# A transformer block on one core: projections as three float32r products, and score masks from small tiles

## Chip, core and metric

One Trainium2 chip, one of its cores. The metric is the device time of one execution in microseconds (us). All rows of a profile come from one profiled execution.

## What is computed

Eight sequences of 256 tokens, 128 channels, float32. Two layers follow one another, each with a residual and a layer norm after it:

```
x1  = layernorm(x + attention_A(x))          # 16 heads of 8, one shared key and value head, biases
h   = x1 + attention_B(rmsnorm(x1) * g1)      # 16 query heads of 64, 4 key and 4 value heads
out = layernorm(x1 + h + moe(rmsnorm(h) * g2))   # 8 experts, top 2, a capacity per expert
```

Both attentions are causal: a score above the diagonal counts as minus infinity, then softmax over the keys, with the row's maximum subtracted. The change concerns attention B: its projections to queries, keys and values, `x @ [wq wk wv]` with 128 rows of weights and 1024 + 256 + 256 columns, and the mask and maximum that are added to its scores.

## The kernel before, in words

The five engines run their own instruction lists, written out by hand, and wait for each other on semaphores. A step `s` runs from -4 to 7. In each step, a different sequence is in a different stage: stage PA (projections of A) works on sequence s+4, MA (maxima of A) on s+3, SA (scores of A) on s+3, TA (output of A, layer norm) on s+2, PB (projections of B) on s+2, MB (maxima of B) on s+1, SB (scores and values of B) on s, TB (output of B, second norm, router) on s-1. Steps -4 to -2 fill this pipeline, steps 0 to 4 hold all stages, steps 5 to 7 empty it. Steps -3, -2, 6 and 7 have instruction lists of their own (`second_step`, `third_step`, `routing_step`, `last_step`); the expert layer follows step 7.

TensorE writes small results into a ring of four PSUM banks (`ps_r`): `fill` takes the next bank in an order fixed by the list `ORDER` and waits until its earlier user has been emptied (`free`); the engine that reads a bank with its last instruction frees it. Scores have four banks of their own (`ps_st`), two pairs, which both attentions use in turn.

Stage PB of a step: VectorE writes the normed tokens `xn` (`normed`, L1552); TensorE turns them (`turn_x`, L728, bank "bx"); ScalarE copies the turned 128x256 to `xT_b` (`turned_x`, L1973) and frees the bank; TensorE projects (`project`, L1031): for each of two tiles of 128 tokens, three float32 products of 512 columns, banks "p00" to "p12", 48 products in all, each of which the trace shows as two records. VectorE multiplies each with the rotary tables (`rotate`, L1493 to L1497) and frees the bank, GpSimd adds the two halves (`add_rotary`, L611), TensorE turns the result (`turn_qk`, L1040), ScalarE and VectorE split it into a float32r high part and a low part (L2055 to L2059, L1509, L1514).

Stage MB forms all scores once with the high parts (`maxima`, L982 and L986, after a mask product at L720), VectorE reduces them to row maxima (L1375), TensorE turns these (L994), ScalarE negates them into bfloat16 (L1967), and a DMA lays them as one row into partition 0 of `nrow` (`rows_of_max`, L514), whose other 127 partitions hold a copy of the causal mask that GpSimd wrote once (L663).

Stage SB: `scores` (L945) forms the scores again, in three pairs of chunks; a chunk is half of the heads of one 128x128 block of keys and queries (two banks). `CHUNKS` (L65) sets the order: both halves of the first diagonal block, then one half of the off-diagonal block with one of the second diagonal block, then the other halves. For each bank one bfloat16 product of 128 rows (L961) writes mask and negated maximum together, with a stationary matrix that is the identity plus a row of ones (`add_row`) or that row alone (`top_row`). It waits for the exponential of the chunk two before. Then six 64-row float32r products a chunk (L972) add the scores. ScalarE takes the exponential of a chunk (L1958), TensorE multiplies with the values (`values`, L1007) and sums the weights (`weights`, L1020).

Stage SA does the mask of attention A otherwise (`scores_a`, L743): sixteen products of 32x32 tiles, four rows of tiles times four columns of them, lay the mask into four banks (L757), then four products of 25 rows, one row of tiles each, add scores and maxima (L762).

The output projection of B (`project_out`, L877) waits for GpSimd's product of values and inverse sums (L648), which hangs on a chain of DMAs from the step before. In step 7, TensorE turns the expert layer's first slots (L1252), which come from a scatter by GpSimd that starts after the ranks of step 6.

Of the kernel before, what the change touches and what calls it, by code (L numbers as in the profile page):

```python
# [24 lines left out]
F32 = mybir.dt.float32  # L25
F32R = mybir.dt.float32r
# [5 lines left out]
P = 128  # L32
# [3 lines left out]
H = 16  # L36
# [28 lines left out]
CHUNKS = [(DIAG0, 0), (DIAG0, 1), (OFF, 0), (DIAG1, 0), (OFF, 1), (DIAG1, 1)]  # L65
KINDS_A = [DIAG0, OFF, DIAG1]
CHUNKS_A = [(kind, half) for kind in KINDS_A for half in range(2)]
# [21 lines left out]
           NB - 2: [(NB - 2, x) for x in ["bm0", "bm1", "bv0", "bm2", "bm3", "bv1", "sm0", "cnt0", "bm4", "bm5", "bv2"]  # L89
                    + [f"bm{i}" for i in range(6, 12)] + ["nmT", "rk0", "bo0", "bo1", "bv3", "sm1"]],  # L90
# [53 lines left out]
def consts():  # L144
# [42 lines left out]
CB_ID, CB_ADD, CB_QMASK, CB_KMASK, CB_ONES, CB_TRI, CB_TOP = (P * i for i in range(7))  # L187
CB_STRIPS = 7 * P
# [3 lines left out]
E_A, E_B = len(CHUNKS_A), len(CHUNKS)  # L192
# [11 lines left out]
def build(nc, x, Wq, bq, Wk, bk, Wv, bv, Wo, bo, g1, g2, wq, wk, wv, wo, router_w, router_b,  # L204
          w1, w2, w3, cf, cb, out):
    with ExitStack() as ctx:
# [15 lines left out]
        def sem(name):  # L222
# [31 lines left out]
        wqkv = sb("wqkv", [P, (H + 2 * HKV) * DB])  # L254
# [17 lines left out]
        xT_b = sb("xT_b", [P, T])  # L272
# [9 lines left out]
        nrow = sb("nrow", [P, H, T], BF16)  # L282
# [40 lines left out]
        xgT = [xT_a, xT_b]  # L323
# [74 lines left out]
        wb_in = sem("wb_in")  # L398
        w12_in, w3_in = sem("w12_in"), sem("w3_in")
# [73 lines left out]
        def _(sp):  # L473
# [12 lines left out]
            for to, of in ((wqkv[:, 0:H * DB], wq), (wqkv[:, H * DB:QB], wk), (wqkv[:, QB:], wv),  # L486
# [85 lines left out]
        def _(pool):  # L572
# [31 lines left out]

            def add_rotary(s, t):
# [37 lines left out]
            for s in range(FIRST, NB):  # L643
                on, u, m = stages(s), s % 2, s - 1
# [1643 lines left out]
```

## Time and profile before

| what | value |
|---|---|
| median of 3 runs | 528.93 us (528.9 to 529.56) |
| profiled execution | 529.01 us, span of its records 527.2 us |
| granted TensorE clock, mean | 0.964 of full speed |
| TensorE (PE) busy | 459.5 us, 87% |
| TensorE weight loads (PEld) busy | 253.9 us, 48% |
| VectorE (DVE) busy | 367.2 us, 70% |
| ScalarE (ACT) busy | 233.3 us, 44% |
| GpSimd (POOL) busy | 162.6 us, 31% |
| chain that ended last | PE 71%, DVE 17%, ACT 5% |

Time is counted from the start of the span. A line number, as L1031, is that of the kernel before. A busy share is an average over stages of different kinds; the windows and the timeline below show single stages. In a timeline a line merges neighbouring instructions of one kind: its duration runs from the first start to the last end, and since matmuls are pipelined, the distance to the start of the next line is what a group costs.

### The profile page before, as it was taken

How to read it: one execution, taken by the hardware profiler on the slowest of the kernel's cores; microseconds unless marked ns; L12 is line 12 of the kernel's file. 1: busy time of each engine (PE TensorE's matmuls, PEld its weight loads, DVE VectorE, ACT ScalarE, POOL GpSimd, SP SyncE). 2: the span in 40 equal slices, each digit the busy share in tenths (PEclk: the TensorE clock that was granted, in tenths of full speed). 3: DMA queues.
4: the chain of work that ended last, by engine and by line, in shares of the span. 5: the costliest groups of instructions: out<-in, count | busy, mean ns of one | idle time of the engine just before them, and what ended most of it. 6: DMA issues, size and time to landing. Idle time of an engine off the chain costs nothing.

```text
span 527.2 us, 8296 instructions
## 1 busy us (share of the span) xinstructions
PE 459.5 (87%) x2932; PEld 253.9 (48%) x2932; DVE 367.2 (70%) x1006; ACT 233.3 (44%) x448; POOL 162.6 (31%) x204
## 2 busy tenths in 40 slices
PE   3766876999999999999999999989988989889940
PEld 1423434445355645645563646446344636566630
DVE  3535688866877686788669777848974545765785
ACT  1252632565384267427543842654243241444532
POOL 5411040410243132315202430403413555043452
PEclk9989898999999999999999999999999899899985
DMA  6500000000002003000300030030071163023223
GB/s 210 201 2 2 1 2 1 1 1 2 2 19 65 2 3 82 2 2 2 82 2 2 13 71 2 3 81 2 2 218 24 34 163 103 1 61 113 62 72 99
DMA packets 19094, 23.93 MB, mean 45 GB/s; under 512 B 2630, under 2 KB 15374, under 8 KB 18158
## 3 DMA queue, kind: packets, MB, share of 16 engines
q1 hardware_dynamic: 15308, 18.29, 12.8%
q0 software_dynamic: 1648, 4.07, 2.7%
q10 hardware_dynamic: 2098, 1.05, 0.7%
q8 instruction: 24, 0.39, 0.3%
q14 instruction: 16, 0.13, 0.1%
HBM read 16.81 MB, written 6.28 MB: 44 GB/s over the span
## 4 chain that ended last, share of the span: by engine, by line
PE 71%; DVE 17%; ACT 5%; issue 3%; POOL 2%; DMA 1%; ACTq 1%; POOLq 0%; DVEq 0%
PE ps_r L1007 8%; PE ps_r L1031 7%; PE ps_st L972 7%; PE ps_r L720 6%; PE ps_r L877 5%; PE ps_st L1277 5%; PE ps_st L961 4%; PE ps_r L778 4%; PE ps_r L854 4%; PE ps_r L1020 4%; DVE rmax_a L1375 2%; PE ps_r L986 2%; PE ps_r L1297 2%; DVE rmax L1375 2%; ACT pt L1958 2%
## 5 line engine op out<-in xcount | busy, mean ns | idle before, releaser
L611 POOL TENSOR_TENSOR qkr<-qkr,prod 128x512 f32<-128x512 f32 (+1 forms) x48 | 52.3, 1095 | 176.2 <-DVE prod L1497 176.0
L1375 DVE TENSOR_REDUCE rmax_a<-ps_r 128x2 f32<-128x512 f32 (+1 forms) x96 | 63.0, 687 | 49.8 <-PE ps_r L854 49.8
L1375 DVE TENSOR_REDUCE rmax<-ps_r 128x2 f32<-128x512 f32 (+1 forms) x96 | 62.4, 684 | 17.2 <-PE ps_r L986 12.8
L720 PE MATMUL ps_r<-cbt 128*128 128x256 bf16 (+1 forms) x192 | 63.9, 333 | 5.3 <-ACT qbuf L2004 2.8
L1958 ACT ACTIVATE pt<-ps_st 128x1024 f32<-128x1024 f32 x48 | 47.0, 1020 | 35.8 <-PE ps_st L972 35.8
L648 POOL TENSOR_TENSOR oT<-pvb,oT 128x1024 f32<-128x1024 f32 x14 | 32.9, 2372 | 69.9 <-DMA oT<-inv_dram 69.9
L1949 ACT ACTIVATE pt<-ps_st 128x1024 f32<-128x1024 f32 x48 | 46.5, 1023 | 16.1 <-PE ps_st L762 15.9
L2037 ACT ACTIVATE pvb<-ps_r 128x512 f32<-128x512 f32 x32 | 19.0, 597 | 74.4 <-PE ps_r L1007 74.1
L1007 PE MATMUL ps_r<-pt,vb 128*64 128x512 f32 x192 | 48.2, 608 | 2.2 <-ACT pt L1958 2.0
L1031 PE MATMUL ps_r<-wqkv,xT_b 128*128 128x512 f32 x96 | 49.2, 618 | 0.8 <-DVE prod L1497 0.5
L720 PEld LDWEIGHTS ps_r<-cbt 128*128 128x128 bf16 x192 | 19.0, 99 | 53.4 <-issue 38.8
L854 PE MATMUL ps_r<-kq_a 128*128 128x512 f32 x84 | 43.3, 553 | 0.0
L972 PE MATMUL ps_st<-qbuf,kbuf 64*128 64x512 f32 x288 | 39.7, 407 | 0.0
L972 PEld LDWEIGHTS ps_st<-qbuf,kbuf 64*128 64x128 f32 x288 | 25.2, 184 | 14.4 <-issue 10.2
L1494 DVE TENSOR_TENSOR qkr<-ps_r,cft 128x512 f32<-128x512 f32 (+1 forms) x48 | 28.6, 595 | 1.3 <-PE ps_r L1031 1.3
L877 PE MATMUL ps_r<-wob,oT 128*128 128x128 f32 x224 | 28.7, 287 | 0.0
L877 PEld LDWEIGHTS ps_r<-wob,oT 128*128 128x128 f32 x224 | 27.8, 202 | 1.3 <-issue 1.2
L986 PE MATMUL ps_r<-kbuf,qbuf 128*128 128x512 f32 x64 | 27.2, 486 | 0.0
L778 PE MATMUL ps_r<-pt,va 128*32 128x512 f32 x192 | 23.9, 600 | 2.8 <-DVE kbuf L1514 2.0
L961 PE MATMUL ps_st<-nrow,cbt 128*128 128x512 bf16 x96 | 25.5, 387 | 0.1
L1031 PEld LDWEIGHTS ps_r<-wqkv,xT_b 128*128 128x128 f32 x96 | 17.7, 197 | 15.4 <-issue 11.6
L1040 PE MATMUL ps_r<-cft,qkr 128*128 128x128 f32 x160 | 23.1, 279 | 2.2 <-DVE prod L1497 1.1
(245 smaller groups left out, 860.5 us busy)
## 6 DMA issues: line engine op xcount, KB each, us to landing
oT<-inv_dram SPq DMA_DIRECT2D x14, 512.0 KB, 5.8
xs_dram<-pvb SPq DMA_DIRECT2D x1, 2048.0 KB
pt<-in_L_ffn_w SPq DMA_DIRECT2D x2, 1024.0 KB, 7.8
ys_dram<-qkr SPq DMA_DIRECT2D x14, 128.0 KB, 1.8
qkr<-xs_dram POOLq DMA_DIRECT2D x4, 256.0 KB, 3.9
x_all<-in_L_attn_x ACTq DMA_DIRECT2D x1, 896.0 KB, 7.2
pvb<-xs_dram POOLq DMA_DIRECT2D x3, 256.0 KB, 4.3
out<-x_all SPq DMA_DIRECT2D x1, 640.0 KB, 3.8
```

The costliest lines, as they stand in the source:

```text
L611: nc.gpsimd.tensor_tensor(part, part, prod[:, (3 * t + i) % 2, 0:w], ALU.add).then_inc(add_in, 1)
L720: nc.tensor.matmul(o[:, :, P * (i >= 4):], ident_b, qmask.unsqueeze(1).broadcast_to([P, heads, P]), start=True, stop=False, skip_group_che ...
L778: mm = nc.tensor.matmul(o[RG * a:RG * (a + 1), :], va[n % 2][:, kt, :], pt_a(kind)[:, 4 * a:4 * a + 4, :], start=i == 0, stop=i == len(blo ...
L854: nc.tensor.matmul(o, q, k, start=False, stop=True, skip_group_check=True).then_inc(full, 1)
L877: mm = nc.tensor.matmul(o[:, 0:C], of, wob[:, j, :], start=j == 0, stop=j == H // 2 - 1)
L961: nc.tensor.matmul(o[b], top_row if kind == OFF else add_row, nrow[:, G * hk:G * (hk + 1), P * qt:P * (qt + 1)], start=True, stop=False)
L972: mm = nc.tensor.matmul(o[b], k, q, start=False, stop=ql, tile_position=(DB * b, 0))
L1007: mm = nc.tensor.matmul(o[DB * b:DB * (b + 1), :], vb[s % 2][:, kt, hk, :], pt_b(kind)[:, G * hk:G * (hk + 1), :], start=j == 0, stop=j == ...
L1031: nc.tensor.matmul(o, xT_b[:, P * t:P * (t + 1)], wqkv[:, 512 * i:512 * (i + 1)], start=True, stop=True).then_inc(full, 1)
L1375: nc.vector.tensor_reduce(heads_of(i), ps_r[:, b, :].rearrange("p (h k) -> p h k", h=4 if i < 4 else 2), AX.X, ALU.max).then_inc(free[b], 1)
L1949: nc.scalar.activation(pt_a(kind)[:, 8 * half:8 * half + 8, :], ps_st[:, c % 2, :, :].rearrange("p b (h t) -> p (b h) t", h=4), ACT.Exp, s ...
L1958: nc.scalar.activation(pt_b(kind)[:, 8 * half:8 * half + 8, :], ps_st[:, c % 2, :, :].rearrange("p b (h t) -> p (b h) t", h=4), ACT.Exp, s ...
```

## The change

The weights of the projections are split once by GpSimd into a float32r high part `w_hi` and a rest `w_lo`, the turned input into `xb_hi` (ScalarE) and `xb_lo` (VectorE); each float32 product becomes three float32r products, high by high, high by low, low by high. The input's bank is freed by VectorE's subtraction. The masks of attention B are laid by the sixteen 32x32 products of attention A (now `four_banks`), only for the blocks on the diagonal; the negated maxima, one row in each of four partitions, are added by four one-row products. Both halves of a block now stand next to each other, so `scores` takes one block a call and waits for both chunks of the call before. In steps 6 and 7 the third call moves ahead of the values of the second tile. The copy of the mask into `nrow` is dropped. Some buffers change places.

```
 DIAG0, OFF, DIAG1 = 0, 1, 2
-CHUNKS = [(DIAG0, 0), (DIAG0, 1), (OFF, 0), (DIAG1, 0), (OFF, 1), (DIAG1, 1)]
-KINDS_A = [DIAG0, OFF, DIAG1]
-CHUNKS_A = [(kind, half) for kind in KINDS_A for half in range(2)]
+KINDS = [DIAG0, OFF, DIAG1]
+CHUNKS = [(kind, half) for kind in KINDS for half in range(2)]
...
-        wqkv = sb("wqkv", [P, (H + 2 * HKV) * DB])
+        w_hi, w_lo = (sb(name, [P, (H + 2 * HKV) * DB], F32R) for name in ("w_hi", "w_lo"))
...
-        xT_b = sb("xT_b", [P, T])
+        xb_hi, xb_lo = (sb(name, [P, T], F32R) for name in ("xb_hi", "xb_lo"))
...
-                    nc.sync.dma_start(nrow[0:1, :, P * t:P * (t + 1)],
+                    nc.sync.dma_start(nrow[::RG, :, P * t:P * (t + 1)],
                                       negmax[H * t:H * (t + 1), :]).then_inc(n_dma, 16)
...
+            def split_weights():
+
+                pool.wait_ge(wb_in, WB_IN)
+                nc.gpsimd.tensor_copy(w_hi[:, :], w_full).then_inc(w_high, 1)
+                pool.wait_ge(w_high, 1)
+                nc.gpsimd.tensor_tensor(w_lo[:, :], w_full, w_hi[:, :].bitcast(F32),
+                                        ALU.subtract).then_inc(w_split, 1)
...
             for s in range(FIRST, NB):
                 on, u, m = stages(s), s % 2, s - 1
+                if s == FIRST + 2:
+                    split_weights()
...
-                    pool.wait_ge(c_in, C_IN)
-                    nc.gpsimd.tensor_copy(nrow[:, :, :].rearrange("p h (t c) -> p (h t) c", t=NT),
-                                          kmask.unsqueeze(1).broadcast_to([P, H * NT, P])).then_inc(prep, 1)
...
-                u = s % 2
-                chunks = (2 * pair, 2 * pair + 1)
-                banks = [[ps_st[:, c % 2, b, :].rearrange("p (h t) -> p h t", h=G) for b in range(2)] for c in chunks]
-                for c, o in zip(chunks, banks):
-                    kind, half = CHUNKS[c]
-                    kt, qt = BLOCKS[kind]
-                    if c < 2:
-                        pe.wait_ge(probs_a, E_A * min(s + AHEAD["SA"] - 1, NB - 1) + (E_A - 1 + c))
-                    if s or c > 1:
-                        pe.wait_ge(probs_b, E_B * s + (c - 1))
-                    for b in range(2):
-                        hk = 2 * half + b
-                        nc.tensor.matmul(o[b], top_row if kind == OFF else add_row,
-                                         nrow[:, G * hk:G * (hk + 1), P * qt:P * (qt + 1)], start=True, stop=False)
...
+                u, kind = s % 2, KINDS[pair]
+                kt, qt = BLOCKS[kind]
+                if pair == 0:
+                    pe.wait_ge(probs_a, E_A * (min(s + AHEAD["SA"] - 1, NB - 1) + 1))
+                if s or pair:
+                    pe.wait_ge(probs_b, E_B * s + 2 * pair)
+                kk, qq = slice(P * kt, P * (kt + 1)), slice(P * qt, P * (qt + 1))
+                o = four_banks(kind)
+                for hk in range(HKV):
+                    nc.tensor.matmul(o[hk], ones_b[RG * hk:RG * hk + 1, :], nrow[RG * hk:RG * hk + 1, :, qq],
+                                     start=kind == OFF, stop=False, tile_position=(RG * hk, 0))
+                for half in range(2):
                     for kl, ql in ((False, False), (True, False), (False, True)):
...
                 o = fill(s, f"bv{i}")
-                pe.wait_ge(probs_b, s * E_B + (1, 2, 4, NCH)[i])
+                pe.wait_ge(probs_b, s * E_B + (1, 2, NCH - 1, NCH)[i])
...
                     o = fill(s, f"p{t}{i}")
-                    nc.tensor.matmul(o, xT_b[:, P * t:P * (t + 1)], wqkv[:, 512 * i:512 * (i + 1)],
-                                     start=True, stop=True).then_inc(full, 1)
+                    for x, w in ((xb_hi, w_hi), (xb_hi, w_lo), (xb_lo, w_hi)):
+                        mm = nc.tensor.matmul(o, x[:, P * t:P * (t + 1)], w[:, 512 * i:512 * (i + 1)],
+                                              start=x is xb_hi and w is w_hi, stop=x is xb_lo)
+                    mm.then_inc(full, 1)
...
                 form_maxima_a(s + 1, 0, 4)
+                pe.wait_ge(w_split, 1)
                 project(s, 0, 0, 3)
...
                 maxima(s, 4, 6)
+                scores(s, 2)
+                maxima(s, 6, 8)
                 values(s, 2)
-                scores(s, 2)
-                maxima(s, 6, 12)
+                maxima(s, 8, 12)
...
                 scores(s, 1)
+                scores(s, 2)
                 values(s, 2)
-                scores(s, 2)
                 turn_slots(0, *GROUPS[0])
...
+            def split_x(s):
+
+                b = RING.bank(s, "bx")
+                dve.wait_ge(xb_in, s + AHEAD["PB"] + 1)
+                nc.vector.tensor_tensor(xb_lo[:, :], ps_r[:, b, 0:T], xb_hi[:, :].bitcast(F32), ALU.subtract) \
+                    .then_inc(free[b], 1)
...
                 normed(n, x1)
+                split_x(s)
                 maxima_a(s + 1, 0, 4)
...
                     residual(s, m)
+                if "PB" in on:
+                    split_x(s)
+                if "TB" in on:
                     mean_square(y, root_t, chain_t, CHAIN_B * m, var_t)
...
+            def turned_xb(s):
+
+                b = filled(act, s, "bx")
+                nc.scalar.activation(xb_hi[:, :], ps_r[:, b, 0:T], ACT.Copy).then_inc(xb_in, 1)
...
                 exp(s, 3)
-                take_values(s, 2)
                 exp(s, 4)
                 exp(s, 5)
+                take_values(s, 2)
```

The last hunk is ScalarE's list in steps 6 and 7. The function that both attentions now call is the loop over 32x32 tiles that stood in `scores_a`:

```
+            def four_banks(kind):
+
                 o = [ps_st[:, a // 2, a % 2, :].rearrange("p (h t) -> p h t", h=4) for a in range(4)]
                 for j in range(4) if kind != OFF else ():
                     for a in range(4):
...
                         nc.tensor.matmul(o[a][RG * j:RG * (j + 1)], ident_b[strip, strip],
                                          kmask_strips[strip, j, :].unsqueeze(1).broadcast_to([RG, 4, P]),
                                          start=True, stop=False, tile_position=(RG * a, RG * j))
+                return o
```

## Rows read from the trace of the kernel before

**Rows 1.** Windows, step 3: us, busy by engine (x instructions), granted clock, DMA share, GB/s.

```profile
252.00:301.00 49.00, 48.73 (x333) 26.66 (x332) 37.34 (x99) 25.78 (x51) 14.21 (x16) 1.00 0.11 24
```

**Rows 2.** Timeline, step -2: start, duration, engine, line, operation, tiles, shape, count, [idle before].

```profile
60.59 0.40 ACT L1973 ACTIVATE xT_b<-ps_r 128x256 f32<-128x256 f32 x1
...
63.18 0.69 DVE L1494 TENSOR_TENSOR qkr<-ps_r,cft 128x512 f32<-128x512 f32 x1 [0.26 <-PE ps_r L1031]
...
73.58 2.49 DVE L1375 TENSOR_REDUCE rmax_a<-ps_r 128x2 f32<-128x512 f32 x4
...
76.21 0.27 PE L865 MATMUL ps_r<-cft,rmax_a 128*16 128x128 f32 x1 [1.59 <-DVE rmax_a L1375]
```

**Rows 3.** Timeline of TensorE, step 3: two projections and what follows them.

```profile
286.83 1.88 PE L1031 MATMUL ps_r<-wqkv,xT_b 128*128 128x512 f32 x4
288.54 0.27 PE L994 MATMUL ps_r<-cft,rmax 128*32 128x128 f32 x1
```

**Rows 4.** Timeline of TensorE, step 3: mask, float32r product of the maxima, next mask.

```profile
257.28 0.39 PE L720 MATMUL ps_r<-cbt 128*128 128x512 bf16 x1
257.32 0.58 PE L854 MATMUL ps_r<-kq_a 128*128 128x512 f32 x1
257.74 0.39 PE L720 MATMUL ps_r<-cbt 128*128 128x512 bf16 x1
```

**Rows 5.** Timeline of TensorE, step 3: masks and score products of one pair.

```profile
262.39 1.04 PE L961 MATMUL ps_st<-nrow,cbt 128*128 128x512 bf16 x4
263.36 1.65 PE L972 MATMUL ps_st<-qbuf,kbuf 64*128 64x512 f32 x12
264.94 0.28 PE L720 MATMUL ps_r<-cbt 128*128 128x256 bf16 x1
```

**Rows 6.** Timeline of TensorE, step 3: attention A's masks and its score products.

```profile
279.06 0.43 PE L757 MATMUL ps_st<-cbt 32*32 32x512 bf16 x16
279.42 0.51 PE L762 MATMUL ps_st<-kq_a 25*128 25x512 f32 x4
279.86 0.28 PE L720 MATMUL ps_r<-cbt 128*128 128x256 bf16 x1
```

**Rows 7.** Timelines of ScalarE and VectorE, step 3, around the turned input.

```profile
273.38 0.38 ACT L1973 ACTIVATE xT_b<-ps_r 128x256 f32<-128x256 f32 x1 [2.96 <-PE ps_r L728]
...
276.04 0.69 DVE L1375 TENSOR_REDUCE rmax_a<-ps_r 128x2 f32<-128x512 f32 x1 [0.84 <-PE ps_r L854]
...
291.35 0.42 DVE L1493 COPY qkr<-ps_r 128x256 f32<-128x256 f32 x1 [0.84 <-PE ps_r L1031]
```

**Rows 8.** GpSimd: its largest products (busy, mean ns), and its first rotary add.

```profile
L648 POOL TENSOR_TENSOR oT<-pvb,oT 128x1024 f32<-128x1024 f32 x14 | 32.9, 2372 | 69.9 <-DMA oT<-inv_dram 69.9
...
64.62 1.28 POOL L611 TENSOR_TENSOR qkr<-qkr,prod 128x512 f32<-128x512 f32 x1 [15.24 <-DVE prod L1497]
```

**Rows 9.** Timeline of VectorE, step -1: the first rotation.

```profile
92.73 0.69 DVE L1494 TENSOR_TENSOR qkr<-ps_r,cft 128x512 f32<-128x512 f32 x1 [1.01 <-PE ps_r L1031]
```

**Rows 10.** Timelines of GpSimd and TensorE, step 5: the product ahead of the output projection.

```profile
357.29 4.72 POOL L648 TENSOR_TENSOR oT<-pvb,oT 128x1024 f32<-128x1024 f32 x2 [14.87 <-DMA oT<-inv_dram]
...
362.52 3.84 PE L877 MATMUL ps_r<-wob,oT 128*128 128x128 f32 x32
```

**Rows 11.** Timelines of TensorE and ScalarE, step 6: second pair, and the turned maxima.

```profile
395.79 1.49 PE L961 MATMUL ps_st<-nrow,cbt 128*128 128x512 bf16 x4
397.21 1.66 PE L972 MATMUL ps_st<-qbuf,kbuf 64*128 64x512 f32 x12
...
398.21 1.94 ACT L1958 ACTIVATE pt<-ps_st 128x1024 f32<-128x1024 f32 x2 [2.49 <-PE ps_st L972]
...
409.10 0.27 PE L994 MATMUL ps_r<-cft,rmax 128*32 128x128 f32 x1 [1.97 <-DVE rmax L1375]
```

**Rows 12.** Timeline of TensorE, step 7: second pair's masks, and the second sums of weights.

```profile
426.26 1.04 PE L961 MATMUL ps_st<-nrow,cbt 128*128 128x512 bf16 x4
...
436.15 3.65 PE L940 MATMUL ps_r<-pt,cft 128*64 128x512 f32 x16 [0.97 <-ACT pt L1958]
```

More of the change, by code:

```diff
@@ L88 @@
            + [(FIRST + 2, x) for x in ["ax", "qkv"] + AM[8:] + ["nm1"]],
-           NB - 2: [(NB - 2, x) for x in ["bm0", "bm1", "bv0", "bm2", "bm3", "bv1", "sm0", "cnt0", "bm4", "bm5", "bv2"]
-                    + [f"bm{i}" for i in range(6, 12)] + ["nmT", "rk0", "bo0", "bo1", "bv3", "sm1"]],
+           NB - 2: [(NB - 2, x) for x in ["bm0", "bm1", "bv0", "bm2", "bm3", "bv1", "sm0", "cnt0", "bm4", "bm5", "bm6", "bm7", "bv2"]
+                    + [f"bm{i}" for i in range(8, 12)] + ["nmT", "rk0", "bo0", "bo1", "bv3", "sm1"]],
            NB - 1: [(NB - 2, "xfT"), (NB - 1, "bv0"), (NB - 2, "lg"), (NB - 1, "bv1"), (NB - 1, "ws00"), (NB - 1, "ws01"),
@@ L186 @@
 CF = CF_PLACES + sum(COUNT)
-CB_ID, CB_ADD, CB_QMASK, CB_KMASK, CB_ONES, CB_TRI, CB_TOP = (P * i for i in range(7))
-CB_STRIPS = 7 * P
+CB_ID, CB_QMASK, CB_ONES, CB_TRI = (P * i for i in range(4))
+CB_STRIPS = 4 * P
 CB = CB_STRIPS + 4 * P
@@ L191 @@
 CHAIN_A, CHAIN_B = 2 * NT + 4 + NT, 2 + 4
[L192 removed]
+E_A, E_B = NCH, NCH
 NROW = 3 * DA
@@ L330, in build @@
         oT = sb("oT", [P, HKV // 2, NT, G, P])
-        flat_w = wqkv[:, :]
         oT_last = [[x.rearrange("p (g c) -> p g c", g=G) for x in y]
-                   for y in ((flat_w[:, 0:512], flat_w[:, 512:1024]), (flat_w[:, 1024:1536], pvs[:, 1, :]))]
+                   for y in ((prod[:, 0, :], prod[:, 1, :]), (pvs[:, 0, :], pvs[:, 1, :]))]
         y = sb("y", [P, NT, C])
@@ L398, in build @@
         wb_in = sem("wb_in")
+        w_high, w_split = sem("w_high"), sem("w_split")
+        xb_in = sem("xb_in")
         w12_in, w3_in = sem("w12_in"), sem("w3_in")
@@ L485, in _ @@
             nc.sync.dma_start(woa[:, :], Wo).then_inc(wo_in, 16)
-            for to, of in ((wqkv[:, 0:H * DB], wq), (wqkv[:, H * DB:QB], wk), (wqkv[:, QB:], wv),
+            for to, of in ((w_full[:, 0:H * DB], wq), (w_full[:, H * DB:QB], wk), (w_full[:, QB:], wv),
                            (rw[:, :], router_w),
@@ L759, in scores_a @@
                                          start=True, stop=False, tile_position=(RG * a, RG * j))
+                return o
+            def scores_a(s, c):
+                n = s + AHEAD["SA"]
+                kind = KINDS[c]
+                kt, qt = BLOCKS[kind]
+                if n or c:
+                    pe.wait_ge(probs_a, E_A * n + 2 * c)
+                if c == 0 and s >= 0:
+                    pe.wait_ge(probs_b, E_B * (s + 1))
+                pe.wait_ge(r_dma[qt], 16 * (n + 1))
+                o = four_banks(kind)
                 for a in range(4):
@@ L911, in counts @@
                     first = max(lo, i + 1)
-                    mm = nc.tensor.matmul(o[:, :, first - lo:, :], cbt[:, CB_ONES:CB_ONES + P],
+                    mm = nc.tensor.matmul(o[:, :, first - lo:, :], ones_b,
                                           oh_b[:, 0:2, i, :].unsqueeze(2).broadcast_to([P, 2, hi - first, E]),
@@ L971, in scores @@
                             q = (qlo if ql else qhi)[u][rows, half::2, qq]
-                            mm = nc.tensor.matmul(o[b], k, q, start=False, stop=ql, tile_position=(DB * b, 0))
+                            mm = nc.tensor.matmul(o[2 * half + b], k, q, start=False, stop=ql,
+                                                  tile_position=(DB * b, 0))
                     mm.then_inc(sc_b, 1)
@@ L1946, in exp_a @@
                 n = s + AHEAD["SA"]
-                kind, half = CHUNKS_A[c]
+                kind, half = CHUNKS[c]
                 act.wait_ge(sc_a, n * E_A + c + 1)
```

43 lines of the change are left out of this document (13 added, 30 removed).

## The prediction

> **What bounds the kernel now.** I read the busy time by stage first. In a middle stage of 49.00 us TensorE is busy for 48.73 at a granted clock of 1.00, VectorE for 37.34 [rows 1]. The program runs five such steps (0 to 4); in them what TensorE no longer does leaves the time, until VectorE runs dry of slack. At both ends it is otherwise: in the third step (-2) TensorE waits 1.59 us for VectorE's maxima [rows 2], and in steps 6 and 7 score pairs wait for ScalarE's exponentials. So I price the parts on TensorE's own timeline and then ask in each stage whether the gain survives.
>
> The profiled execution took 529.01 us (span 527.2), 0.08 above the median 528.93; the sum is made against it. A measurement of this kernel can tell about 0.2% (1.06 us) from no change.
>
> **The projections.** Two whole float32 projections of 512 columns stand back to back between 286.83 and 288.54: four records, 0.855 us a projection, 0.214 for one pass of 512 columns [rows 3]. A float32r product of that size (the maxima) with the bfloat16 mask ahead of it takes 0.46 for both, start to start [rows 4], so about 0.23 each: it is one pass, not four. Three products come to 3 x 0.214 = 0.64 at least and 0.69 at most; I take 0.66, as three of one type in a row are nearer to the row of four records. Gain 0.195 a projection, 1.17 a step of six. There are 48 of them, in steps -2 to 5.
>
> **The masks and strips.** Now each of three score pairs of a step issues four 128-row mask products, 0.97 us to the first score product; the twelve score products after them take 1.58 and stay [rows 5]. The change puts sixteen 32x32 products (the pairs on the diagonal) and four one-row strips there. The first attention already does the former: sixteen in 0.36, from 279.06 to 279.42; and its four 25-row products, one in each bank, take 0.44 [rows 6]. The strips are bounded below by one pass, 0.21, and above by these 0.44, which they resemble in tile shape and banks; they are bfloat16 and a mode change is part of the 0.44, so I take 0.40, near the upper end. A diagonal pair then costs 0.76 for 0.97 (gain 0.21), the off-diagonal one 0.40 (gain 0.57): 0.21 + 0.21 + 0.57 = 0.99 a step.
>
> The 0.44 against one pass of 0.21 shows 0.23 beyond the stream where the array goes from one tile shape to another. The Trainium skill, "TensorEngine Tiling (Array Packing)", section Key Properties, says that changing the tiling mode, not merely the tile, drains TensorE. That speaks against this change, which passes through one more shape in an off-diagonal pair and two more in a diagonal one; by it a drain would come on top, and the first rival prices that.
>
> **The added wait.** The bank of the turned input is now emptied by VectorE's subtraction, behind ScalarE's copy, so two engines stand in line for it. The subtraction is 128x256 out of PSUM; the nearest row is a copy of that size, 0.42 [rows 7]. In a middle step ScalarE's copy ends at 273.76, VectorE would split until about 274.3, and behind it stand the mean square and two maxima; but VectorE idles 0.84 before the second of these, at 276.04 [rows 7], so 0.42 fits. If this cover were gone, 0.42 a step would go to the banks TensorE fills next. Further on, VectorE works almost without pause through the rotations, so I take 0.1 a step off for TensorE arriving early at a bank. A score pair now waits for both exponentials of the pair before it, where each bank's masks waited for their own; in a middle step four or more maxima lie between two pairs and hide it. Middle step: 1.17 + 0.99 - 0.1 = 2.06, five of them **10.3**.
>
> **Step -2.** There the split stands ahead of the first four maxima, and ScalarE's copy ends only at 60.99 (60.59 + 0.40), behind two exponentials. VectorE waits, splits until 61.45, then reduces four maxima at 0.61 (four in 2.49), and starts the rotations at 63.9 instead of 63.18. From there to the transpose that waits for the last maximum VectorE has no slack [rows 2]. So faster projections give nothing and **0.7 is lost**. GpSimd's split of the weights is hidden: two passes over 1536 columns, at 2.37 for 1024 columns some 3.5 us each, 7.0 together, in a gap of 15.24 us that ends with the first rotary add [rows 8]; without that cover up to 7 us would stand before the projections. The mask fill of the rows that GpSimd no longer does, the shorter table and the maxima written to four partitions instead of one cost or give nothing: VectorE or ScalarE ends the waits near them, not a DMA.
>
> **Step -1.** VectorE waits 1.01 for the first projection here [rows 9], room for the split, and three passes are fewer than four whatever the clock. I take 1.0 of the 1.2: **-1.0**.
>
> **Step 5.** Scores save time ahead of the output projection, but that needs GpSimd's product, which ends at 362.01 (357.29 + 4.72) while TensorE starts at 362.52 [rows 10]; only 0.45 can be used and TensorE will newly wait there. Later VectorE's rotations bound it, and I count 0.3 of the projections: **-0.75**.
>
> **Step 6.** The first pair gives 0.2. From the second on the order changes. Now: masks at 395.79, score products 1.42 later, exponentials 1.0 after these (1.94 for two), and the transposed maxima at 409.10, 13.31 after the masks [rows 11]. New, counted from the masks' start: strips to 0.5 (the clock is low, 1.42 for 0.97), exponentials from 1.5 to 3.45, third pair from 3.5 to 5.85, two maxima, values once the fifth exponential ends (6.3) from 6.6 to 8.5, four maxima, whose reductions end at 11.45; transposes at 11.6. Gain 1.7 to 1.8. ScalarE's copy of these values moves behind both exponentials of the third pair; it ends at about 9.1, and its bank is wanted again by the last of the four maxima at 9.5. Together **-2.0**.
>
> **Step 7.** The first pair gains nothing, as the transposes behind it wait for the second norm. From the second pair's masks (426.26) to the second sums of weights (436.15) it is 9.89 now [rows 12]. New, counted in the same way: exponentials 1.4 to 3.35, third pair 3.4 to 5.75, fifth exponential done at 6.2, values 6.25 to 8.1, slots to 8.45, and the sums wait for nothing: **-1.4**. The slots' first load must have landed by 8.1; it hangs on step 6 and moves with it by 1.8 only, so a few tenths of a new wait are possible.
>
> Sum: 0.7 - 1.0 - 10.3 - 0.75 - 2.0 - 1.4 = -14.75; 529.0 - 14.75 = **514.3 us**.
>
> **Rivals.**
>
> *Shape changes cost more.* Each pair pays another 0.23, so a strip stage costs 0.67: a diagonal pair loses 0.06, the other gains 0.30, 0.18 a step for 0.99. Five steps lose 4.05 of the gain, steps 6 and 7 about 0.9: 519.2. For it: the 0.23 just shown. Against: 16 tiles in 0.36 include a change too, and leave only 0.15 for it. This is the rule of the tiling page (Trainium skill) taken at its worst.
>
> *VectorE becomes the bound in the middle steps.* The projections sit among maxima and rotations; if VectorE's run there is already as long as TensorE's, 1.07 a step (5.35) and half of step -1 are not seen: 520.1. For it: steps -2 and 5. Against: 37.34 busy of 49.00 [rows 1] and the idle 0.84.
>
> *Strips and products run at the stream's rate.* With 0.21 a strip stage and 0.64 a projection a middle step gives 1.56 + 1.28 - 0.1 = 2.74: 3.4 more, and about 0.8 in the late steps: 510.1.
>
> *A split product streams twice,* as a float32 record does (0.427): 1.28 a projection, 0.43 more than now, 2.56 a step less 0.99. Middle steps +7.8, steps -2, -1 and 5 together +2.7, steps 6 and 7 -3.4: 536.1, slower. It decides from 0.34 a product on, where a middle step gains nothing. Against: 0.46 for mask and product. That the compiler turns the three products back into float32 ones is the same case, worse.
>
> **Numbers.** Forecast 0.60, drains 0.10, VectorE 0.12, stream's rate 0.13, slower 0.05. The forecast's own range is 511.5 to 517.5; with the next cases 509.5 to 520.5, which leaves out the slow case and some tails. All cases but the last are faster by more than 0.2%: faster 0.93, within 0.2% 0.02 for mishaps that add up, slower 0.05.
>
> **What would show it.** 144 float32r records at the projections' line, three in about 0.66; sixteen strip products in 0.36 and four in 0.35 to 0.44 before the second attention's scores; a middle step about 2.1 shorter; VectorE's rotations in step -2 starting 0.7 later; a wait of about 0.7 for GpSimd in step 5; the third score pair ahead of the values in steps 6 and 7. Wrong if the granted clock falls in the middle steps, if TensorE there waits more than 0.5 a step for VectorE, or if a product takes over 0.25.

## The result: faster, by a little over half of the forecast

| what | before | after |
|---|---|---|
| median | 528.91 us of 4 runs (528.59 to 529.56) | 521.0 us of 4 runs (520.61 to 523.07) |
| profiled execution, span | 529.01, 527.2 | 520.61, 518.8 |
| granted TensorE clock, mean | 0.964 | 0.965 |
| TensorE, VectorE, GpSimd busy | 459.5, 367.2, 162.6 us | 444.8, 371.3, 165.0 us |
| chain that ended last | PE 71%, DVE 17%, ACT 5%, DMA 1% | PE 61%, DVE 20%, ACT 6%, DMA 5% |

The ratio is 0.986, 95% interval 0.983 to 0.989: faster, 0.5 us above the whole range (to 520.5) and 3.5 us above the forecast's own (to 517.5). TensorE is busy 14.7 us less, about what the forecast took off the end (14.75), but the span lost only 8.4. The chain says where the rest went: VectorE and the DMAs hold larger shares of it than before. Two of the six runs of the version called split earlier below (524.6 and 525.34 us) were in a slower state of the chip, so its figures are those of its other four.

To place it, the span is cut at operations that both kernels have: VectorE's cast of attention A's keys at the end of step -1, and its reciprocal of the sums at the start of steps 1 to 7.

| stage | forecast | before, us | after, us | difference |
|---|---|---|---|---|
| to the end of step -1 | -0.3 | 105.90 | 106.87 | +0.97 |
| steps 0 to 4 | -10.3 | 240.57 | 234.38 | -6.19 |
| step 5 | -0.75 | 40.41 | 39.77 | -0.64 |
| step 6 | -2.0 | 34.86 | 30.21 | -4.65 |
| step 7, experts, end | -1.4 | 105.46 | 107.57 | +2.11 |

The five middle steps gain 1.86, 1.70, -0.04, 1.15 and 1.52. Windows of two of them, steps 2 and 3, in the changed kernel, to be read beside [rows 1] (us, busy by engine, granted clock, DMA share, GB/s):

```profile
201.00:249.40 48.40, 46.74 (x368) 26.81 (x366) 38.71 (x97) 25.18 (x49) 14.22 (x16) 1.00 0.11 24
...
249.40:296.60 47.20, 46.66 (x368) 26.79 (x366) 37.52 (x97) 25.05 (x49) 14.22 (x16) 1.00 0.11 25
```

The clock stays full, and TensorE has 46.7 us of work in each. What it lacks is work to do at once: without any it was 0.27 us of the window before, and is 1.66 in step 2 and 0.54 in step 3.

**The sizes.** TensorE's timeline in step 3: masks and strips (beside [rows 5, 6]), then projections (beside [rows 3]).

```profile
259.22 0.58 PE L984 MATMUL ps_r<-kbuf,qbuf 128*128 128x256 f32 x2
259.74 0.40 PE L965 MATMUL ps_st<-nrow,cbt 1*128 1x512 bf16 x4
260.06 1.65 PE L973 MATMUL ps_st<-qbuf,kbuf 64*128 64x512 f32 x12
...
263.17 0.43 PE L751 MATMUL ps_st<-cbt 32*32 32x512 bf16 x16
263.54 0.39 PE L965 MATMUL ps_st<-nrow,cbt 1*128 1x512 bf16 x4
263.87 1.66 PE L973 MATMUL ps_st<-qbuf,kbuf 64*128 64x512 f32 x12
...
273.65 0.39 PE L1034 MATMUL ps_r<-w_hi,xb_hi 128*128 128x512 f32 x1
273.88 0.40 PE L1034 MATMUL ps_r<-w_lo,xb_hi 128*128 128x512 f32 x1
274.11 0.39 PE L1034 MATMUL ps_r<-w_hi,xb_lo 128*128 128x512 f32 x1
274.34 0.28 PE L722 MATMUL ps_r<-cbt 128*128 128x256 bf16 x1
...
279.74 0.50 PE L1034 MATMUL ps_r<-w_hi,xb_hi 128*128 128x512 f32 x1
280.08 0.40 PE L1034 MATMUL ps_r<-w_lo,xb_hi 128*128 128x512 f32 x1
```

Start to start, four strips take 0.32 to 0.33 and sixteen masks 0.37. A product of a projection takes 0.23, so 0.69 for three; the first one behind a float32 transpose takes 0.34 (279.74 to 280.08). The six projections of the step together take 4.49 where they took 5.39: 0.90 saved, not 1.17.

**The wait that took step 2.** Timelines of GpSimd, VectorE and TensorE in step 2:

```profile
210.88 4.71 POOL L653 TENSOR_TENSOR oT<-pvb,oT 128x1024 f32<-128x1024 f32 x2 [11.92 <-DMA oT<-inv_dram]
...
211.41 1.26 DVE L1379 TENSOR_REDUCE rmax<-ps_r 128x4 f32<-128x512 f32 x2
212.58 0.69 DVE L1341 TENSOR_TENSOR root_a_a<-root_a_r 128x4 f32<-128x4 f32 x1
213.31 2.30 DVE L1343 TENSOR_TENSOR root_a_a<-root_a_a,root_a_v 128x4 f32<-128x4 f32 x1
215.64 0.17 DVE L1345 TENSOR_SCALAR root_a_a<-root_a_a 128x4 f32<-128x4 f32 x1
...
217.47 1.28 DVE L1379 TENSOR_REDUCE rmax<-ps_r 128x2 f32<-128x512 f32 x2
...
218.21 0.28 PE L872 MATMUL ps_r<-cft,rmax_a 128*16 128x128 f32 x1 [1.09 <-DVE rmax L1379]
218.81 2.05 PE L884 MATMUL ps_r<-wob,oT 128*128 128x128 f32 x16 [0.32 <-DVE rmax L1379]
```

Two multiplications of 128x4 on VectorE, 0.15 and 0.16 us in step 0 of the same trace, where GpSimd has no such product, take 0.69 and 2.30, and the second ends at 215.61, 0.02 behind GpSimd's product (210.88 + 4.71). Behind them stand the rest of the layer norm, xn, and only then the maxima of bm4 and bm5, whose banks TensorE needs next: it waits 1.09 and 0.32. The chain of waits has the same two operations:

```profile
212.67 0.62 DVE root_a_a L1341
...
213.31 2.31 DVE root_a_a L1343
...
217.56 1.21 DVE rmax L1379 x2
218.81 2.05 PE ps_r L884 x16
```

In the kernel before, the first of these operations was held as well (timeline of VectorE, step 2), but TensorE, with longer masks ahead of it, came later and did not wait there:

```profile
215.36 1.35 DVE L1337 TENSOR_TENSOR root_a_a<-root_a_r 128x4 f32<-128x4 f32 x1
```

GpSimd's product itself also ended later in this step: 15.94 us after the reciprocal that opens it, where it was 14.45 before, as the load ahead of it landed later. Why that load was later isn't shown.

**The ends.** Step -2 (beside [rows 2]), timelines of VectorE and TensorE; then the windows around it and in step 7 (columns as above).

```profile
60.95 0.42 DVE L1481 TENSOR_TENSOR xb_lo<-ps_r,xb_hi 128x256 fp32r<-128x256 f32 x1 [2.80 <-ACT xb_hi L2038]
...
61.43 0.39 PE L722 MATMUL ps_r<-cbt 128*128 128x512 bf16 x1 [1.41 <-DVE xb_lo L1481]
...
69.37 0.63 PE L1034 MATMUL ps_r<-w_lo,xb_hi 128*128 128x512 f32 x1
69.79 0.63 PE L1034 MATMUL ps_r<-w_hi,xb_lo 128*128 128x512 f32 x1
...
77.78 0.27 PE L872 MATMUL ps_r<-cft,rmax_a 128*16 128x128 f32 x1 [1.59 <-DVE rmax_a L1379]
```

```profile
68.00:74.00 6.00, 5.60 (x23) 3.24 (x26) 5.38 (x13) 0.27 (x1) 2.55 (x3) 0.72 0.01 1
...
420.00:424.00 4.00, 3.85 (x18) 1.53 (x16) 0.00 (x0) 2.05 (x2) 1.50 (x2) 0.58 0.10 27
```

TensorE waits 1.41 for a bank that VectorE's subtraction frees late, then 0.28 and 0.84 for two more, and then runs at the 1.2 GHz level for part of the second tile: 0.42 us a product (69.37 to 69.79) instead of 0.23. VectorE idles 0.43 for these products and 0.72 for the maxima behind them, and the transposed maxima come 1.57 us later than before (77.78 for 76.21).

In step 7 another chain now ends last, that of the token slots (start, us, what):

```profile
413.06 3.47 DMA xs_dram<-x_all,sidx
...
416.79 5.12 DMA xs_dram<-x_all,sidx
...
422.50 3.30 DMA qkr<-xs_dram
...
425.85 0.44 PE ps_r L1256 x2
...
426.55 3.62 PE ps_r L947 x15
```

Scatter, load, transpose: TensorE waits 1.08 for the load, and the sums behind it start 11.05 after the second strips (415.50), where it was 9.89 [rows 12].

### The profile page after: what moved, and what is told of

Its sections match the earlier page's. It is cut to its first block, busy times and chain, and to the rows that moved or that the text cites. A ratio compares the mean times of both kernels' runs of the same rounds, so it can differ in the third digit from the quotient of the medians.

```text
span 518.8 us, 8905 instructions
## 1 busy us (share of the span) xinstructions
PE 444.8 (86%) x3236; PEld 257.7 (50%) x3236; DVE 371.3 (72%) x1014; ACT 233.0 (45%) x448; POOL 165.0 (32%) x205
## 4 chain that ended last, share of the span: by engine, by line
PE 61%; DVE 20%; ACT 6%; DMA 5%; issue 5%; POOL 2%; ACTq 1%; POOLq 0%; DVEq 0%
PE ps_r L1009 7%; PE ps_r L1034 6%; PE ps_r L722 5%; PE ps_st L1281 5%; PE ps_st L973 4%; PE ps_r L884 4%; PE ps_r L785 4%; PE ps_r L861 3%; PE ps_r L1022 3%; DMA xs_dram<-x_all,sidx 3%; DVE rmax_a L1379 3%; DVE rmax L1379 2%; PE ps_r L1301 2%; DVE qbuf L1520 2%; PE ps_r L988 2%
## 5 line engine op out<-in xcount | busy, mean ns | idle before, releaser
L1964 ACT ACTIVATE pt<-ps_st 128x1024 f32<-128x1024 f32 x48 | 46.6, 1024 | 15.7 <-PE ps_st L769 15.5
L1009 PE MATMUL ps_r<-pt,vb 128*64 128x512 f32 x192 | 49.4, 621 | 0.3 <-ACT pt L1973 0.2
L861 PE MATMUL ps_r<-kq_a 128*128 128x512 f32 x84 | 42.0, 536 | 0.0
L884 PE MATMUL ps_r<-wob,oT 128*128 128x128 f32 x224 | 27.4, 278 | 0.7 <-DVE rmax L1379 0.6
L884 PEld LDWEIGHTS ps_r<-wob,oT 128*128 128x128 f32 x224 | 26.2, 192 | 2.5 <-issue 1.3
L1520 DVE TENSOR_TENSOR qbuf<-ps_r,qbuf 128x512 fp32r<-128x512 f32 x32 | 20.6, 685 | 5.8 <-ACT qbuf L2075 5.8
L1034 PE MATMUL ps_r<-w_hi,xb_hi 128*128 128x512 f32 x48 | 21.7, 452 | 1.7 <-DVE prod L1508 0.9
L623 POOL DMA_INDIRECT xs_dram<-x_all,sidx x14 | 13.8, 988 | 28.5 <-DVE sidx L1794 15.8
```

The lines of the kernel that those rows point to most:

```text
L861: nc.tensor.matmul(o, q, k, start=False, stop=True, skip_group_check=True).then_inc(full, 1)
L884: mm = nc.tensor.matmul(o[:, 0:C], of, wob[:, j, :], start=j == 0, stop=j == H // 2 - 1)
L1009: mm = nc.tensor.matmul(o[DB * b:DB * (b + 1), :], vb[s % 2][:, kt, hk, :], pt_b(kind)[:, G * hk:G * (hk + 1), :], start=j == 0, stop=j == ...
L1034: mm = nc.tensor.matmul(o, x[:, P * t:P * (t + 1)], w[:, 512 * i:512 * (i + 1)], start=x is xb_hi and w is w_hi, stop=x is xb_lo)
L1964: nc.scalar.activation(pt_a(kind)[:, 8 * half:8 * half + 8, :], ps_st[:, c % 2, :, :].rearrange("p b (h t) -> p (b h) t", h=4), ACT.Exp, s ...
```

## The experiments

Steps in us, and the gain against before in brackets, from one profiled execution each; "rest" is step 7 and what follows. Masks alone to split earlier ran on one chip (before: 528.67, 17 runs), the last four on another (before: 528.74, 11 runs). The ratios are not exactly the quotients of the medians. Step 0 is counted from the cast at the end of step -1. In all ten traces the granted clock stays full from 100 to 379 us, so the middle steps can be compared from single executions; what lies around them cannot, as the low stretches of the clock differ there.

| kernel | step 0 | 1 | 2 | 3 | 4 | rest | median (range), ratio to before, interval |
|---|---|---|---|---|---|---|---|
| before | 47.86 | 48.48 | 48.37 | 48.36 | 47.50 | 105.46 | |
| after | 46.00 (1.86) | 46.78 (1.70) | 48.41 (-0.04) | 47.21 (1.15) | 45.98 (1.52) | 107.57 | 521.0 (520.6 to 523.1), 0.986, 0.983 to 0.989 |
| masks alone | 46.93 (0.93) | 47.71 (0.77) | 48.32 (0.05) | 47.82 (0.54) | 47.15 (0.35) | 104.84 | 522.58 (521.1 to 525.5), 0.990, 0.986 to 0.993 |
| old mask cost | 46.94 (0.92) | 47.64 (0.84) | 47.58 (0.79) | 47.57 (0.79) | 46.71 (0.79) | 107.04 | 524.64 (522.8 to 528.3), 0.994, 0.991 to 0.996 |
| maxima first | 47.11 (0.75) | 46.75 (1.73) | 46.67 (1.70) | 46.67 (1.69) | 45.79 (1.71) | 105.78 | 522.02 (517.9 to 524.6), 0.989, 0.985 to 0.993 |
| split earlier | 46.04 (1.82) | 46.75 (1.73) | 47.99 (0.38) | 46.93 (1.43) | 46.69 (0.81) | 105.41 | 517.63 (516.1 to 522.3), 0.982, 0.976 to 0.988 |
| after, again | 46.03 (1.83) | 47.25 (1.23) | 47.98 (0.39) | 46.85 (1.51) | 46.66 (0.84) | 105.99 | 521.99 (520.8 to 524.5), 0.988, 0.985 to 0.990 |
| half GpSimd product | 46.01 (1.85) | 46.75 (1.73) | 46.68 (1.69) | 46.66 (1.70) | 45.80 (1.70) | 105.29 | 518.11 (516.9 to 519.9), 0.979, 0.978 to 0.981 |
| both orders | 46.01 (1.85) | 46.73 (1.75) | 46.66 (1.71) | 46.65 (1.71) | 45.81 (1.69) | 108.87 | 519.69 (517.8 to 521.5), 0.982, 0.979 to 0.985 |
| slots later | 46.03 (1.83) | 46.72 (1.76) | 46.67 (1.70) | 46.67 (1.69) | 45.82 (1.68) | 105.03 | 516.18 (514.0 to 520.0), 0.979, 0.976 to 0.982 |

**Masks alone.** One part taken out: the projections are the float32 ones of before, without any split.

```
-  for x, w in ((xb_hi, w_hi), (xb_hi, w_lo), (xb_lo, w_hi)):
-      mm = nc.tensor.matmul(o, x[...], w[...], start=x is xb_hi and w is w_hi, stop=x is xb_lo)
+  nc.tensor.matmul(o, xT_b[...], wqkv[...], start=True, stop=True).then_inc(full, 1)
```

> The changed kernel with the float32 projections of before (one product of about 0.85 us per tile, no split of weights or input); masks, strips and the new order of steps 6 and 7 stay. Theory A (TensorE's saved time is real, but in the middle steps the input normalisation on VectorE ends last once both parts are in): the masks save about 0.91 us in each of six steps and the end of step 6 gains about 3 us, so 522.5 to 524 us, a gain of 5 to 6.5 of the 7.9; with the gain of the projections alone the two parts sum to more than 7.9. Rival (each part gives its own share plainly): the projections save 0.90 in each of five steps and lose 1 us at steps -2 and -1, 3.5 us in all, so this kernel stands at 524.5 us, and the two parts sum to 7.9.

**Old mask cost.** The other part taken out (GpSimd clears `nrow` once, ahead of the first maxima).

```
-  o = four_banks(kind)
+  o = [ps_st[:, a // 2, a % 2, :].rearrange("p (h t) -> p h t", h=4) for a in range(4)]
   for hk in range(HKV):
-      nc.tensor.matmul(o[hk], ones_b[...], nrow[RG * hk:RG * hk + 1, :, qq], start=kind == OFF, ...)
+      nc.tensor.matmul(o[hk], ident_b, nrow[:, :, qq], start=True, stop=False)
```

> The changed kernel with one 128-row product of 512 columns per bank in place of the 32x32 products and the strips, the cost of the masks before (0.24 us each, 0.97 for four); it leaves out the second attention's causal masks and puts the row maximum on one key row only. Theory A: the projections' part alone gives 2.5 to 4 us, so 525 to 526.5 us, and with the masks' part the two sum to more than 7.9. Rival (plain shares): 524.5 us minus what the new order of step 6 gives, about 523, with the masks' part making up the rest to 7.9 exactly.

Measured: 6.1 us and 4.0 us against before on that chip, together 10.1; the changed kernel has 6.75 (528.74 less 521.99) to 7.9. Both stand near what theory A gave, the second a little under its band (524.64 for 525 to 526.5). That the two sum to more doesn't decide for it, though: both versions keep the new order of step 6, so the sum counts its gain twice (step 6 gains 3.4 and 3.0 in their traces). The steps tell more. Over the five middle steps the parts gain 2.6 and 4.1, together 6.8, where both at once gain 6.2, and 5.8 in the second trace (after, again); the largest difference is in step 2, 0.84 for -0.04 and 0.39. The projections alone give 0.79 to 0.92 in every middle step; the masks alone give 0.93 in step 0 and 0.05 in step 2. The masks' saving falls ahead of the maxima that TensorE waits for, most of the projections' behind them.

**Maxima first.** In VectorE's list of a middle step:

```
   maxima(s, 2, 4)
+  maxima(s, 4, 6)
+  own_maxima_a(s, 4, 6)
   layernorm_a(s)
   normed(n, x1_all[:, NT * n:NT * (n + 1), :])
-  maxima(s, 4, 6)
-  own_maxima_a(s, 4, 7)
+  own_maxima_a(s, 6, 7)
```

> In the middle steps VectorE takes the maxima of banks bm4, bm5, am4, am5 ahead of the first layer norm's Newton step and xn, instead of behind them. Theory A (the Newton operations are held until GpSimd's product of 4.71 us ends, and with them the banks that TensorE turns on): the waits ahead of the turned maxima and the output projection (1.09 and 0.32 us in step 2, 0.29 in step 3) go, 1.5 to 3 us over the middle steps, so 518 to 519.5 us; the Newton operations take 0.16 us each wherever they start after GpSimd's product has ended. Rival B (VectorE's sum of work sets the length of a step): the waits only move to the next bank, within 0.5 us of the changed kernel's 521.0. Rival C (xn becomes late instead): TensorE waits at the turned input, slower by 0.5 to 2 us.

Timelines of VectorE and TensorE, step 2, then TensorE in step 0:

```profile
217.00 0.15 DVE L1341 TENSOR_TENSOR root_a_a<-root_a_r 128x4 f32<-128x4 f32 x1
217.18 0.16 DVE L1343 TENSOR_TENSOR root_a_a<-root_a_a,root_a_v 128x4 f32<-128x4 f32 x1
...
217.85 0.28 PE L872 MATMUL ps_r<-cft,rmax_a 128*16 128x128 f32 x1
217.97 1.95 PE L884 MATMUL ps_r<-wob,oT 128*128 128x128 f32 x16
...
129.06 0.44 PE L730 MATMUL ps_r<-cft,xn 128*128 128x128 f32 x2 [0.87 <-DVE xn L1563]
```

The operations take 0.15 and 0.16, no wait is left ahead of the turned maxima and the output projection, and steps 1 to 4 gain 1.69 to 1.73 each. In step 0, where GpSimd has no such product, rival C holds instead: xn is late, TensorE waits 0.87 for it, and the step gains 0.75 for 1.86. The profiled execution is 517.91, just under what theory A gave (518 to 519.5) and 2.7 us under the changed kernel's; the median of six runs (522.02) shows no gain: see the last section on the spread.

**Split earlier.** In ScalarE's list of step -2:

```
+  turned_xb(s)
   exp_a(s, 2)
   exp_a(s, 3)
-  turned_xb(s)
```

> In the third step (step -2) ScalarE takes the input's rounded part ahead of the two exponentials of the first attention, not behind them. Theory A (the 1.41 us wait of TensorE at the fourth maxima bank, and the fall of the granted clock behind it, came from the split input landing behind 1.94 us of exponentials): the rounded part lands about 1.5 us earlier, the step ends about 1.5 us earlier, the second tile's products stay at 0.23 us, and the whole is 519.3 to 520 us. Rival (the exponentials, 0.41 us later, or VectorE's maxima then end last): a gain under 0.4 us, 520.6 to 521.2.

Timelines of VectorE and TensorE, and the window, in step -2:

```profile
61.56 0.42 DVE L1481 TENSOR_TENSOR xb_lo<-ps_r,xb_hi 128x256 fp32r<-128x256 f32 x1 [0.97 <-ACT xb_hi L2038]
...
69.83 0.40 PE L1034 MATMUL ps_r<-w_lo,xb_hi 128*128 128x512 f32 x1
70.07 0.39 PE L1034 MATMUL ps_r<-w_hi,xb_lo 128*128 128x512 f32 x1
...
77.05 0.27 PE L872 MATMUL ps_r<-cft,rmax_a 128*16 128x128 f32 x1 [1.61 <-DVE rmax_a L1379]
```

```profile
68.00:74.00 6.00, 5.30 (x30) 2.53 (x30) 5.79 (x14) 0.48 (x2) 2.99 (x4) 1.00 0.00 1
```

VectorE's wait is 0.97 for 2.80, TensorE's wait of 1.41 is gone, the products stay at 0.23 and the clock at 1.00. In this execution xn came 2.4 us later than before, for what lies ahead of it, and still step -1 ends 0.59 us earlier than before, where the changed kernel ended it 0.97 later: 1.56 won. That this is theory A's number is partly chance. The late xn stands against it; for it stands that the clock has no low stretch here between 58 us and step 0, where before and the changed kernel have two each. From the turned xn to the transposed maxima alone, the step takes 17.93 us before (58.28 to 76.21), 19.57 in the changed kernel (58.21 to 77.78), 18.25 in its second trace (60.33 to 78.58), where TensorE waits for the bank too (1.30) but the clock stays full, and 16.40 here (60.65 to 77.05). So the order is worth about 1.8 in this step, and the low stretch cost about 1.3. The two later versions with this order also end step -1 earlier than before (by 1.32 and 0.87), all others with the split end it later (by 0.2 to 3.9). The profiled execution is 517.48; the interval (0.976 to 0.988) touches that of the changed kernel, so the runs don't settle the gain.

**After, again.** The changed kernel once more, beside the next three.

> The changed kernel itself once more. If falls of the granted clock behind TensorE's waits (each some 4 us at the 1.2 GHz level) differ from one execution to the next, its runs spread by several us (519 to 525) and a higher mean clock goes with a lower time; if it is steady, all stand within 1 us of 521.0.

Six runs from 520.76 to 524.49: a spread, as the first theory says. The order is only rough: mean clocks of 0.968, 0.965, 0.959, 0.96, 0.953 and 0.954 stand with 521.09, 521.82, 520.76, 523.02, 522.15 and 524.49.

**Half GpSimd product.** GpSimd's list: `for k in range(1)` for `for k in range(HKV // 2)`.

> GpSimd forms only the first half of the product of values and reciprocal sums (2.37 us in place of 4.71), nothing else changes; the second half of the heads stays undivided. Theory A (VectorE's Newton operations are held by that product): the operations of the first layer norm take 0.16 us each in steps 2 and 3 (not 0.69 and 2.30, and 1.64), xn and the maxima behind it come 1.6 to 3 us earlier in those steps, TensorE's waits of 1.09, 0.32 and 0.29 us go, and the steps 1 to 4 shorten by about 1.7 us each against the kernel before; 518 to 519.5 us in executions without further clock falls. Rival B (the operations wait for ScalarE's roots or a bank instead): they stay as long, and steps 2 and 3 gain 0 and 1.2 us as in the changed kernel.

Timelines of GpSimd, VectorE and TensorE, step 2:

```profile
211.95 2.36 POOL L653 TENSOR_TENSOR oT<-pvb,oT 128x1024 f32<-128x1024 f32 x1 [10.11 <-DMA oT<-inv_dram]
...
215.48 0.15 DVE L1341 TENSOR_TENSOR root_a_a<-root_a_r 128x4 f32<-128x4 f32 x1
215.67 0.16 DVE L1343 TENSOR_TENSOR root_a_a<-root_a_a,root_a_v 128x4 f32<-128x4 f32 x1
...
219.94 0.28 PE L872 MATMUL ps_r<-cft,rmax_a 128*16 128x128 f32 x1
```

VectorE's list is the changed kernel's; only GpSimd's product is shorter, and ends (214.31) before VectorE is there. The operations take 0.15 and 0.16, the waits are gone, steps 1 to 4 gain 1.69 to 1.73; the median, 518.11, lies in theory A's band. That is the cause of the middle steps' loss, shown from the other side.

The traces show it a third way. Counted from the reciprocal that opens a step, GpSimd's product ends at 14.13, 15.94, 14.55 and 14.19 us in steps 1 to 4 of the changed kernel, and these steps gain 1.70, -0.04, 1.15 and 1.52. Its second trace (after, again) has ends of 14.58, 15.53, 14.21 and 14.85, split earlier 14.00, 15.53, 14.28 and 14.91. In all twelve, end and gain add up to between 15.7 and 15.9: every tenth of a us by which the product ends later is a tenth lost.

**Both orders**, the reorder of VectorE in steps 1 to 4 only.

> The two reorders together: the rounded part ahead of the exponentials in the third step, and VectorE's maxima ahead of the layer norm in steps 1 to 4 only. Theory A: step -2 and -1 gain the 1.5 us of the first, steps 1 to 4 gain 1.7 us each, so that the step 4 ends 9 us earlier than in the kernel before (5.2 in the changed kernel) and the whole takes 516 to 517.5 us. Rival (what the middle steps gain is waited for again in steps 5 to 7, where GpSimd's chain of DMAs sets the pace): 518.5 to 520.

**Slots later.** As both orders, and in step 7:

```
-  turn_slots(0, *GROUPS[0])
-  find_experts(0)
   wide_weights(s, 1)
+  turn_slots(0, *GROUPS[0])
+  find_experts(0)
```

> As c1, and in step 7 TensorE turns the first token slots behind the second sums of the weights instead of ahead of them, as their load ended last there (a wait of 1.08 us in the changed kernel). Theory A (the loaded slots end last in step 7): the wait goes and the end comes 0.5 to 1.2 us earlier than c1. Rival (VectorE's chain of reciprocals and products behind the sums ends last anyway, or the load lands as late for the first expert product): within 0.4 us of c1.

In both, the five middle steps gain 1.68 to 1.85 each, and step 4 ends 10.0 and 9.5 us earlier than before (5.2 in the changed kernel): theory A up to there. The first then gives some back: 519.69, within its rival's band; its profiled execution has the clock at the low level in step 6 and twice from 424 on. The second is the fastest version here, 516.18; its interval lies below that of the changed kernel on the same chip, but touches that of both orders alone, so what the slots' move adds isn't settled by the medians. By the trace (TensorE and GpSimd, step 7) it is little:

```profile
411.34 0.40 PE L965 MATMUL ps_st<-nrow,cbt 1*128 1x512 bf16 x4
...
419.27 3.63 PE L947 MATMUL ps_r<-pt,cft 128*64 128x512 f32 x16
422.83 0.44 PE L1256 MATMUL ps_r<-cft,qkr 128*128 128x128 f32 x2
...
421.57 4.69 POOL L653 TENSOR_TENSOR oT<-pvb,oT 128x1024 f32<-128x1024 f32 x2
...
426.41 1.80 PE L884 MATMUL ps_r<-wob,oT 128*128 128x128 f32 x14 [1.27 <-POOL oT L653]
```

The sums now start 7.93 after the second strips, 1.96 less than before, and nothing waits for the load. But GpSimd's product, which stands behind the scatters and the load in its queue, ends at 426.26 and the output projection waits 1.27 for it. Step 7 and what follows take 105.03 us, 0.4 less than before.

## Why the prediction missed

*The middle steps, -10.3: wrong, and the main miss* (-6.19). Two errors. The term of 2.06 a step was too large: with the wait taken away, by either experiment, a step gains 1.70 (8.7 in five with half the GpSimd product or with both orders). The projections give 0.79 to 0.92 when alone, not 1.17, as three products take 0.69 and more behind a change of kind, not 0.66; the masks give 0.93, not 0.99 (strips 0.32 for 0.40, but about 0.1 more where the shapes change). That is 1.6 us. The other 2.5 us are the step "in them what TensorE no longer does leaves the time": in steps 2 to 4 a new wait takes it. The prediction had named the sign, a wait of TensorE for VectorE of more than 0.5 a step; in step 2 it is 1.41 (1.09 and 0.32). The second rival came near the number (520.1) with VectorE, yet not by its reason: VectorE is busy 38 of 48 us, and it is the order of its list, held by GpSimd, that ends last. The windows of busy time that I argued from can't show that.

*Shape changes.* Entering the strips takes 0.52 from the last product's start (259.22 to 259.74), where a mask of the maxima follows a product after 0.42 [rows 4]; the sixteen masks are entered at a like price (0.41 for 0.33), so nothing like 0.23 a pair. The Trainium skill, "TensorEngine Tiling (Array Packing)", section Key Properties, says that a change of the tiling mode drains TensorE; the rows agree in sign, at about 0.1 us. The rival falls, as do those of the stream's rate (a strip group is 0.32, not 0.21) and of products that stream twice (0.23).

*Step -2, +0.7, and step -1, -1.0: wrong in size, +0.97 together.* The copy behind two exponentials was seen, and VectorE's rotations did start later, by 0.5 (63.68 for 63.18). What was left out is TensorE: it waited for the same bank, its clock fell, and the second tile's products became the late ones. The size isn't the price of the split alone: with the clock's low stretches elsewhere, the same kernel stood at +2.24 here (after, again), and masks alone, without any split, at +1.77. The split of the weights was hidden, as forecast (1.47 + 3.45 us from 49.28 on, the first projection at 62.12).

*Step 5, -0.75: the size held* (-0.64), partly by luck. In this trace the forecast wait for GpSimd's product doesn't come; TensorE waits 0.54 for ScalarE's exponentials (354.44) and later for VectorE's rotations, and with half the product the step gains no more than 0.70. In split earlier that wait is there (0.55 at 355.81), and the step gains 0.13.

*Step 6, -2.0: too small* (-4.65). The order gave what was worked out: from the strips at 388.77 to the transposed maxima at 400.25 it is 11.48 us, 11.6 in the forecast. The rest is the clock, which I had taken as it stood in one trace: before, TensorE ran slowly in the sums of weights and masks from 393.22 on and in the output projection of this step (5.38 us, from 409.54 to 414.92); now that projection takes 3.74 at the full clock (400.69 to 404.43). The other traces bear it out: with the new masks and no low stretch in step 6 it gains 4.2 to 4.65 (four versions), with one 3.5 and 3.4 (half the product, masks alone), with a longer one 2.2 (both orders).

*Step 7, -1.4: wrong.* TensorE's own order is worth more than that (9.89 to 7.93 when it is let), but the load that I set aside as "a few tenths" ends last: TensorE gets the slots 21.91 us after the first scatter (403.94 to 425.85), and 21.0 to 21.7 after it in the seven other traces where it waits for them. Before, it came to them 21.94 after the first scatter (412.80 to 434.75) and didn't wait. Where the load doesn't end last, in slots later, GpSimd's product does. In the profiled execution the clock fell there as well (0.58 from 420 to 424), and again at 444. Without any fall (split earlier) the rest takes 105.41, as before, where the clock fell once there (at 454).

The profiled execution of slots later, the fastest of its six (513.99), reaches the forecast's 15 us by chance: less in the middle, more in step 6. By the medians slots later gains 12.6.

## What to carry on

Before a saving on the bounding engine is counted over a whole step, mark in its timeline which wait it runs into next: what is saved ahead of a slot that another engine frees on its own clock (here the masks, ahead of two maxima) is lost, what is saved behind it (the projections) stays. In an engine's list written by hand, put what frees banks ahead of a chain that may be held, such as small operations on SBUF beside a long GpSimd operation. And a stage whose own chain is DMAs keeps its length when the engines beside it get faster.

## What the runs showed of the hardware

**VectorE behind GpSimd.** Multiplications of 128x4 with both inputs in SBUF took 0.69 and 2.30 us beside a GpSimd product of two SBUF tiles and ended with it to 0.02 us; without it, 0.15. One got in between GpSimd's two instructions (it ended at 213.27, the first of them, 2.36 long by the row of the half product, at 213.24), and the next was held for all of the second. Maxima read from PSUM in the same stretch (211.41 to 212.67) took 0.63 each, not more than elsewhere (four in 2.49 [rows 2]). The Trainium skill, "SBUF — State Buffer", section SBUF: two separate sides, says that the two engines share a pair of ports under an exclusive lock for a whole instruction, and that a VectorE operation with two SBUF inputs asks for it against a GpSimd operation that reads SBUF. The trace agrees, by these numbers.

**The clock.** Its low stretches move from execution to execution and with small edits: behind the first 50 us before had them around 58, 88, 392, 410 and 454 us, the changed kernel around 68, 92, 420 and 444, split earlier none between 58 and 498. Where I looked, TensorE had waited shortly before (1.41 and 0.84 ahead of 68; 1.34 ahead of 420). But a wait alone doesn't bring one: in its second trace the changed kernel had none behind the same waits of step -2 (1.30 and 0.84), in its first none behind waits of 1.88 us (ahead of 387.26) and 1.59 us (ahead of 400.25), and its mean clock is that of before (0.965 and 0.964). Time goes with the mean clock in slots later: 514.0 to 516.2 us at 0.963 to 0.966, 520.0 and 519.5 at 0.950 and 0.958. What widens the runs of the changed versions, from 1.0 us in the first four runs of before to between 2.5 and 6.7, wasn't isolated; before itself spread by 5.2 us over 17 runs on one chip and by 2.8 over 11 on the other.
